# Ranking of tokens in three column blocks, with ten units of expert 0 spread over the counts

### What is the reference?

```python
def _route(tokens, router_w):
    T = tokens.shape[0]
    E = router_w.shape[0]
    capacity = int(math.ceil(T / E * CAPACITY_FACTOR))
    logits = tokens @ router_w.T
    probs = jax.nn.softmax(logits, axis=-1)
    top1_idx = jnp.argmax(probs, axis=-1)
    top1_prob = jnp.max(probs, axis=-1)
    order = jnp.lexsort((-top1_prob, top1_idx))
    sorted_e = top1_idx[order]
    counts = jnp.bincount(top1_idx, length=E)
    start = jnp.cumsum(counts) - counts
    pos_in_group = jnp.arange(T) - start[sorted_e]
    keep_sorted = pos_in_group < capacity
    keep = jnp.zeros((T,), bool).at[order].set(keep_sorted)
    return jnp.where(keep, top1_idx, 0).astype(jnp.int32)
...
for e in range(E):
    h = jax.nn.relu(tokens @ W1[e] + b1[e])
    y = h @ W2[e] + b2[e]
    out = out + jnp.where((final_e == e)[:, None], y, 0.0)
```

### What was edited?

The columns of the ranking are cut into three blocks of 8, 4 and 4 tiles, each with its own set of places and its own release of the scatter. The places take fewer operations: what doesn't depend on the counts is computed once ahead of the compares. Ten units of expert 0 are spread evenly over the 48 counts, and eight are left behind them. The operation y0(0) moves to six steps into the third block.

```diff
+COLUMNS = [(0, 8), (8, 12), (12, 16)]
+COUNT_BANK = (2, 3, 1)
+RANKED = [(n, t) for n in range(len(COLUMNS)) for t in range(NT)]
...
                 for t in range(NT):
-                    if t % TPB == 0:
-                        pool.wait_ge(S["slot"], t // TPB + 1)
+                    for n, (first, _) in enumerate(COLUMNS):
+                        if t == first:
+                            pool.wait_ge(S["slot"], n + 1)
...
                 def compare(u):
-                    n, t = u // NT, u % NT
-                    first = TPB * n
-                    own = min(max(t - first, 0), TPB) * P
-                    rest_at = own + (P if t // TPB == n else 0)
+                    n, t = RANKED[u]
+                    first, last = COLUMNS[n]
+                    wide = P * (last - first)
+                    own = min(max(t - first, 0), last - first) * P
+                    rest_at = own + (P if first <= t < last else 0)
                     if u >= 4:
                         dve.wait_ge(S["count"], u - 3)
-                    mine, their = before[:, u % 4], prow[:, T * n:T * (n + 1)]
+                    mine, their = before[:, u % 4, 0:wide], prow[:, P * first:P * last]
...
+                step(V.tensor_scalar(kept[:], best[:], float(E) - 0.5, None, ALU.is_lt))
+                step(V.tensor_scalar(slot[:], best[:], -float(CAP), float((E - 1) * CAP), ALU.mult, ALU.add))
+                V.tensor_tensor(slot[:], slot[:], trash[:], ALU.subtract)
+
                 def places(n):
-                    h = slice(TPB * n, TPB * (n + 1))
+                    first, last = COLUMNS[n]
+                    h = slice(first, last)
                     dve.wait_ge(S["count"], NT * (n + 1))
-                    step(V.tensor_tensor(ex[:, h], bank[2 + n][:, 0:TPB * E].rearrange("p (t e) -> p t e", e=E), oh[:, h], ALU.mult))
+                    got = bank[COUNT_BANK[n]][:, 0:E * (last - first)]
+                    step(V.tensor_tensor(ex[:, h], got.rearrange("p (t e) -> p t e", e=E), oh[:, h], ALU.mult))
                     step(V.tensor_reduce(rnk[:, h], ex[:, h], AX.X, ALU.add))
-                    V.tensor_scalar(nz[:, h], rnk[:, h], float(CAP), None, ALU.is_lt)
-                    step(V.tensor_scalar(top[:, h], best[:, h], float(E) - 0.5, None, ALU.is_lt))
-                    step(V.tensor_tensor(nz[:, h], nz[:, h], top[:, h], ALU.mult))
-                    step(V.scalar_tensor_tensor(slot[:, h], best[:, h], -float(CAP), rnk[:, h], ALU.mult, ALU.add))
-                    step(V.scalar_tensor_tensor(slot[:, h], slot[:, h], float((E - 1) * CAP), trash[:, h], ALU.add, ALU.subtract))
+                    V.scalar_tensor_tensor(nz[:, h], rnk[:, h], float(CAP), kept[:, h], ALU.is_lt, ALU.mult)
+                    step(V.tensor_tensor(slot[:, h], slot[:, h], rnk[:, h], ALU.add))
                     step(V.tensor_tensor(slot[:, h], slot[:, h], nz[:, h], ALU.mult))
                     V.tensor_tensor(slot_i[:, h], slot[:, h], trash[:, h], ALU.add).then_inc(S["slot"], 1)

-                for u in range(NB * NT):
+                for u in range(len(RANKED)):
                     compare(u)
                     if u == NT + 2:
                         places(0)
-                    if u == 31:
+                    if u == 2 * NT + 2:
+                        places(1)
+                    if u == 2 * NT + 5:
                         y0(0)
-                places(1)
+                places(2)
...
                 def counts(u):
-                    n, t = u // NT, u % NT
+                    n, t = RANKED[u]
+                    first, last = COLUMNS[n]
                     pe.wait_ge(S["before"], u + 1)
-                    for i in range(TPB):
-                        ins = mm(bank[2 + n][:, E * i:E * (i + 1)], before[:, u % 4, P * i:P * (i + 1)], ohb[:, t, :], start=t == 0 and i == 0, stop=t == NT - 1, skip_group_check=True)
+                    for i in range(last - first):
+                        ins = mm(bank[COUNT_BANK[n]][:, E * i:E * (i + 1)], before[:, u % 4, P * i:P * (i + 1)], ohb[:, t, :],
+                                 start=t == 0 and i == 0, stop=t == NT - 1, skip_group_check=True)
                     ins.then_inc(S["count"], 1)
...
-                for u in range(NB * NT):
+                for u in range(len(RANKED)):
                     counts(u)
-                    if u % 8 == 1 or u >= NT and u % 4 == 1:
+                    if done - 2 < 10 * (u + 1) // len(RANKED):
                         expert0(done)
                         done += 1
                 for i in range(done, FC * (NCH + 1)):
                     expert0(i)
```

More of the change, by code:

```diff
@@ L130, in build @@
         top, esum, prob, best, rnk, nz, slot = (sb(f"r_{n}", [P, NT]) for n in ("top", "esum", "prob", "best", "rnk", "nz", "slot"))
+        kept = sb("r_kept", [P, NT])
         at_zero = sb("r_at_zero", [P, NT])
@@ L705, in compare @@
                     if u >= 4:
                         dve.wait_ge(S["count"], u - 3)
-                    mine, their = before[:, u % 4], prow[:, T * n:T * (n + 1)]
+                    mine, their = before[:, u % 4, 0:wide], prow[:, P * first:P * last]
                     if own > 0:
                         ins = V.tensor_scalar(mine[:, 0:own], their[:, 0:own], prob[:, t:t + 1], None, ALU.is_lt)
-                    if rest_at < T:
+                    if rest_at < wide:
                         ins = V.tensor_scalar(mine[:, rest_at:], their[:, rest_at:], prob[:, t:t + 1], None, ALU.is_le)
-                    if t // TPB == n:
+                    if first <= t < last:
```

### What does the profiler show before the change?

One profiled execution on the slowest core, in us unless ns is written; L12 is line 12 of the kernel. 1 busy time (PEld: TensorE's weight loads), 2 busy tenths in 40 slices (PEclk: granted clock), 3 DMA queues, 4 the chain that ended last, 5 costly groups with the idle time before them and its releaser, 6 DMA issues.

```text
span 459.5 us, 11317 instructions
## 1 busy us (share of the span) xinstructions
PE 331.7 (72%) x4822; PEld 243.9 (53%) x4822; DVE 227.5 (50%) x642; ACT 175.0 (38%) x365; POOL 122.4 (27%) x148
## 2 busy tenths in 40 slices
PE   1757629887886558768999994185379688999960
PEld 1433416655654457546687784031367366777750
DVE  5689517676650034599416111614763996151112
ACT  4520415755676127211226440258262112254410
POOL 7431000000000072005631445340030036404460
PEclk9985658999998575667999998569555669999995
DMA  6997310121007700000124531600000001134416
GB/s 170 190 217 146 105 41 9 26 56 21 9 10 252 229 0 1 0 2 30 35 72 113 171 114 37 184 1 0 0 0 1 1 19 40 58 107 150 136 57 192
DMA packets 42082, 34.50 MB, mean 75 GB/s; under 512 B 10304, under 2 KB 38512, under 8 KB 41872
## 3 DMA queue, kind: packets, MB, share of 16 engines
q1 hardware_dynamic: 39664, 29.36, 25.0%
q0 software_dynamic: 2368, 4.41, 3.0%
HBM read 21.75 MB, written 10.13 MB: 69 GB/s over the span
## 4 chain that ended last, share of the span: by engine, by line
PE 39%; DVE 22%; SPq 11%; issue 10%; DMA 8%; ACT 5%; POOL 4%; POOLq 0%; DVEq 0%
PE psum L1055 8%; PE psum L1035 7%; PE psum L988 5%; DVE stacks L711 5%; DVE stacks L709 4%; SPq L211 4%; DMA m_stack<-mt 4%; PE psum L979 3%; SPq L227 3%; PE psum L836 3%; ACT xn L409 2%; SPq L230 2%; DVE st L542 2%; PE psum L825 2%; PE psum L1072 2%
## 5 line engine op out<-in xcount | busy, mean ns | idle before, releaser
L445 ACT ACTIVATE prT<-psum 128x384 f32<-128x384 f32 (+1 forms) x128 | 54.1, 474 | 63.2 <-PE psum L881 62.9
L591 DVE TENSOR_REDUCE negm<-psum 128x4 f32<-128x768 f32 (+1 forms) x64 | 57.8, 920 | 34.3 <-PE psum L881 33.9
L385 POOL DMA_INDIRECT ex_out<-yg,number x42 | 39.4, 938 | 63.5 <-DVE yg L765 54.3
L380 POOL DMA_INDIRECT ex_in<-xn,slot_i x32 | 33.7, 1054 | 78.2 <-DVE slot_i L728 69.6
L868 PE MATMUL psum<-band,eye 64*64 64x256 bf16 x448 | 36.7, 316 | 22.4 <-DMA stacks<-m_stack 13.8
L472 ACT ACTIVATE stacks<-psum,b 128x512 f32<-128x512 f32 x32 | 22.0, 687 | 69.3 <-PE psum L979 69.3
L881 PE MATMUL psum<-stacks 64*64 64x192 bf16 (+1 forms) x1024 | 45.6, 267 | 0.0
L409 ACT ACTIVATE xn<-x,ln_shift,ln_rstd 128x128 f32<-128x128 f32 x64 | 26.3, 483 | 44.0 <-DVE ln_shift L553 43.8
L489 ACT ACTIVATE stacks<-psum,b 128x320 f32<-128x320 f32 x56 | 29.5, 527 | 34.6 <-PE psum L1035 34.2
L1055 PE MATMUL psum<-w,stacks 128*128 128x128 f32 (+1 forms) x336 | 42.6, 280 | 0.0
L825 PE MATMUL psum<-ident,xn 128*128 128x128 f32 x64 | 16.8, 414 | 35.6 <-ACT xn L409 35.6
(11 more groups left out here) (144 smaller groups left out, 483.7 us busy)
## 6 DMA issues: line engine op xcount, KB each, us to landing
w<-in_W SPq DMA_DIRECT2D x32, 256.0 KB, 3.2
stacks<-parts SPq DMA_DIRECT2D x48, 128.0 KB, 4.9
ex_in<-in_empty SPq DMA_DIRECT2D x2, 1128.8 KB, 9.6
stacks<-ex_out SPq DMA_DIRECT2D x8, 256.0 KB, 3.5
xg<-ex_in SPq DMA_DIRECT2D x28, 64.5 KB, 2.1
x<-in_x SPq DMA_DIRECT2D x4, 256.0 KB, 2.9
stacks<-in_zero_row SPq DMA_DIRECT2D x2, 512.0 KB, 7.5
stacks<-in_max_rows SPq DMA_DIRECT2D x2, 512.0 KB, 9.4
```

The costliest lines, as they stand in the source:

```text
L385: nc.gpsimd.indirect_dma_start(ex_out[f], bass.IndirectOffsetOnAxis(ap=number[0:m, e, j:j + 1], axis=0), yg[0:m, e % 2, j, :], None).then_ ...
L445: nc.scalar.activation(prT[:, b % 4, c, 2 * r:2 * (r + 1), cols], got[:, :, cols], ACT.Exp).then_inc(exp_ok, 1)
L591: V.tensor_reduce(negm[:, (b // 2) % 2, b % 2, :, 2 * c:2 * (c + 1)], psum[:, 2 * (u % 2):2 * (u % 2) + 2, 0:2 * KEYS].rearrange("p r (g k ...
```

### How long did it take before?

| what | value |
|---|---|
| median of 3 runs | 459.67 us (455.19 to 462.11) |
| the profiled execution, its own time | 461.33 us |
| its span in the trace | 459.5 us |
| mean granted TensorE clock in it | 0.808 |
| PE busy | 331.7 us (72%) |
| DVE busy | 227.5 us (50%) |
| ACT busy | 175.0 us (38%) |
| POOL busy | 122.4 us (27%) |

### Faster or slower?

Run time went up by 1.9%.

The changed kernel takes 465.41 us (463.13 to 468.85, 4 runs), the kernel before 460.89 us (455.19 to 463.18, 4 runs). The ratio is 1.019, 95% interval 1.013 to 1.025: slower, though whether by more than 2% stays open. (Ratios compare undisturbed runs, so they need not be the quotient of the medians.) The profiled execution took 468.85 us, its span is 467.0 us against 459.5.

A forecast was written before the change was run, and what follows sets the result against it. VectorE's chain through counts, places, scatter and gathers was taken to set the order, beside TensorE's tail. Tail 5.25 us shorter, last count about 4 us later: about 1.2 us earlier, taken as 1.1 per expert layer; 457.5 us, range 452 to 463.

The forecast's parts named there:

- The tail: TensorE's units of expert 0 behind the last count: three units leave, shrinking it by 5.25 us from 17.86 to 12.6 us.
- VectorE's extra work: Count loop: narrower compares some 1.9 us net, third set of places about 1.3, moved operations 0.5; shorter places give back some.
- The waits for counts: VectorE in the loop: only a few, four buffers covering 1.6 us of a 1.75 us unit; last count about 4 us later.
- The way to slower that it named: TensorE at half clock through the loop, units about 4 us, each stalling VectorE some 2 us; time near 472 us.
- The scatter: GpSimd between the two halves: idle only 2.52 us, so finer places give back at most that, less the later start.

### Why was the prediction wrong?

The forecast was a gain of 1.1 us for each expert layer, 457.5 us, and it came out as 465.41 us, outside the range of 452 to 463. Of the four parts of its sum three held, and the one for the waits did not.

- **The tail: as forecast.** Three units of expert 0 were to leave the stretch behind the last count and shorten it by 5.25 us to 12.6. It went from 17.69 to 12.43 us in both layers.
- **VectorE's extra work: as forecast.** Narrower compares, a third set of places and the operations moved ahead were to add some 2.9 us net, and y0 inside the loop takes 0.6 us more. VectorE's stretch from the logits to its last compare grew by 9.2 and 9.6 us; without the waits in it, 6.05 and 6.16 us, that is 3.2 and 3.5 us. (A set of places for eight tiles went from nine operations to six and became 0.5 us shorter; the forecast counted eight and took 0.4.)
- **The waits for counts: the step that failed.** The forecast had the last count about 4 us later, which leaves half a microsecond for "a few waits for counts", since four buffers of 512 columns cover 1.6 us and a unit takes 1.75. The last count came 8.7 and 9.1 us later, and some 6.1 us of that were VectorE waiting for counts behind a unit. Three things were overlooked. First, 1.75 us is a unit at full clock, read from the tail, but for most of the first half of the loop, from about 200 to 216 us, the granted clock was 0.50. Two whole units there took 3.5 to 3.8 us and cost waits of 2.44 and 2.20 us. Second, what the buffers must cover is not the unit alone but the unit with the rounds of counts on both sides of it: 2.27 us at full clock against the 1.56 us of four compares, a wait of 0.70 us where the forecast has 0.15. Two units at full clock cost that each. Third, the first long wait is not a matter of buffers: the places of the first block wait for its last count, and the even spread put a unit just ahead of that.
- **The way to slower that it named had the mechanism, and the sum left it out.** It had TensorE at half clock through the whole loop, a stall of 2 us for each unit and 472 us. Two units of ten held VectorE in that way in each layer, and with the shorter waits behind two more that was enough.
- **The scatter: the bound held, and was not the whole of it.** GpSimd could give back at most the 2.52 us that it stood idle. Its last scatter ended 2.8 and 3.2 us later instead, because the slots came later.

The main cause of the outcome, shown by a run: VectorE's waits of some 6 us a layer for counts that stand behind units of expert 0, about half of them because those units ran at half clock. With 16 small matmuls of no use added to the rounds of the first block, the clock was full some 12 us earlier, all waits for counts fell from 6.4 to 3.2 us, the first transpose came 3.2 and 2.7 us earlier, and the ratio to the kernel before fell from 1.019 (1.013 to 1.025) to 1.005 (1.001 to 1.010). With eight buffers between compares and counts in place of four, and the places four rounds later, the waits fell to 1.2 us and the last count came 6 us earlier behind the first compare. The kernel's time hardly followed (464.66 us, ratio 1.012): in one layer a scatter took 5.74 us, and TensorE stood idle for 4.24 us until the tokens came. Ahead of the counts the changed kernel thus loses some 6.1 us to waits and 3.2 to 3.5 to VectorE's work, less 0.5 because its last count follows the last compare more closely; the shorter tail gives back 5.26, and 3.5 and 3.9 us a layer are left.

What the change meant to win could then not be had by one of its parts either. The three blocks with six units in the loop took 474.41 us (ratio 1.034): they pay VectorE's work and waits of 3.7 and 4.1 us, and nothing leaves the tail. Ten units on the two old blocks took 470.63 us (1.020): the units were done early, and TensorE stood idle until the tokens came, for 7.69 us in the layer where a scatter was held for 6.35 us and for 3.49 us in the other, where none was; behind that gap it ran at a lower clock. In the kernel before, TensorE's tail and the gathers behind the scatter ended almost together. Its first transpose came 5.6 us behind the end of the last scatter; where TensorE stood waiting for the tokens, with ten units on the old blocks or with eight buffers, it came 4.2 to 4.4 us behind it. So by our estimate a shorter tail alone can give at most some 1.2 to 1.4 us a layer.

The Trainium skill says in "TensorE: Matmul & The Clock Gate", section "Loop structure matters more than you think", that the loop nest decides whether matmuls run at the full clock. The traces agree in part: the same units took 1.75 us in the dense tail at 1.00 and 3.5 to 3.8 us among the counts at 0.50, but further on in the same loop, from 216 to 220 us, the clock was 1.00 as well.

### What carries over to other kernels?

Price work that is moved between two engines' handshakes at the clock granted in the stretch it moves to, not in the one it comes from, and hold its longest piece, with the steps on both sides of it, against what the buffers cover there; narrower steps shrink the cover with them. Ask also what waits for the last item of a group, and put no long piece right ahead of it. Where two paths end together, as the tail and the scatter did here, shortening one gives little until the other is shorter too.

### What did the runs show of the hardware?

- The granted clock in a loop of short bursts changed with little. An unused matmul of 256 columns in each of 16 rounds brought it to 1.00 some 12 us earlier with ten units in the loop, left it at 0.50 to 0.53 until 212 us in the kernel before, and with six units and three blocks it rose and fell back to 0.50 until 223 us. What decides between them stays open.
- A scatter on GpSimd takes 0.96 us beside an idle VectorE and 0.96 to 1.55 us beside the compares of the kernel before. Twice, where VectorE compared without waiting, one took 5.74 and 6.35 us (with eight buffers, and with ten units on the old blocks). In the changed kernel one of 3.25 us ended 0.13 us behind a wait of VectorE of 0.70 us; with the unused matmuls two of 2.28 and 3.25 us ended in such a wait or just behind it. So VectorE's waits, the loss here, may also have given GpSimd room. The Trainium skill, "SBUF — State Buffer", section "SBUF: two separate sides", has VectorE and GpSimd share a port pair under an exclusive lock, with GpSimd unable to write descriptors while VectorE runs an operation in a mode that uses two ports. The long scatters agree with that. But the same compares let every scatter through within 1.55 us in the kernel before, so compares without a gap do not decide it alone, and what does stays open. No run here took the lock away, so that it is the cause is argued, not shown.
